# Reordering the work of five engines in an attention loop, and writing a row of maxima with four transfers of single numbers

## The edit

Auxiliary tasks are spread over a pair's eight units, and where each engine takes up its share of them moves, often ahead of the unit's own work. The two rotations on GpSimd are taken apart. The row of maxima is written by four transfers, one per tile, each of single numbers, so that queries stand in it in their own order; the matmul of maxima then takes 128 adjacent queries as weights instead of every fourth. SyncE's transfers follow the new order.

```diff
@@ -81,6 +81,7 @@
 MAXES = 4 * TB
 RING = 4
 FILLS = 10
+OUT_AT = (7, 12)
 LEAD = 3
 P_UP, V_UP = 1024.0, 1024.0
 
@@ -91,12 +92,12 @@
     at = {u: [] for u in range(UNITS)}
     for p in range(PAIRS):
         at[8 * p].append(("pr", 0, p + LEAD))
-        at[8 * p + 1].append(("pr", 1, p + LEAD))
-        at[8 * p + 2].append(("kl", p + LEAD))
+        at[8 * p + 3].append(("pr", 1, p + LEAD))
         at[8 * p + 5].append(("ot", p - 1))
+        at[8 * p + 6].append(("kl", p + LEAD))
     for g in range(PAIRS // 2):
         for n in range(2):
-            at[16 * g + 7 + n].append(("op", g - 1, n))
+            at[16 * g + OUT_AT[n]].append(("op", g - 1, n))
     return at
 
 
@@ -390,7 +391,7 @@
 
         def shifts(i, s):
 
-            return 16 * ((s // 2 if i is None else PAIRS * i + s // 2) + 1)
+            return 16 * TB * ((s // 2 if i is None else PAIRS * i + s // 2) + 1)
 
         def pair_count(i, r):
 
@@ -514,24 +515,24 @@
                 sp.dma_start(lat_st[:].bitcast(F32).rearrange("p z a t -> p z (a t)")[:, bass.ds(par, 1), :],
                              lat_dram[bass.ds(b, 1)].rearrange("b p n -> p b n")).then_inc(staged_l, 16)
 
+            def fill_part(i, r, w):
+
+                sp.wait_ge(s_eo, 2 * pair_count(i, r) + w + 1)
+                for x in range(2):
+                    for h in range(2):
+                        sp.dma_start(rows_f[RD + 32 * w:RD + 32 * (w + 1), r % 2, x, h],
+                                     turns[32 * (2 * x + h):32 * (2 * x + h + 1), 0, w]).then_inc(filled[r % 2], 16)
+
+            def fill_rest(i, r):
+
+                sp.wait_ge(s_kl, pair_count(i, r) + 1)
+                for h in range(2):
+                    sp.dma_start(rows_f[SPARE:RD, r % 2, 1, h], kl_f[h * KL:h * KL + QL]).then_inc(filled[r % 2], 16)
+                fill_part(i, r, 1)
+
             def fill(i, r):
-
-                done, z = filled[r % 2], r % 2
-                for w in range(2):
-                    sp.wait_ge(s_eo, 2 * pair_count(i, r) + w + 1)
-                    for x in range(2):
-                        for h in range(2):
-                            sp.dma_start(rows_f[RD + 32 * w:RD + 32 * (w + 1), z, x, h],
-                                         turns[32 * (2 * x + h):32 * (2 * x + h + 1), 0, w]).then_inc(done, 16)
-                    if w == 0:
-                        sp.wait_ge(s_kl, pair_count(i, r) + 1)
-                        for h in range(2):
-                            sp.dma_start(rows_f[SPARE:RD, z, 1, h], kl_f[h * KL:h * KL + QL]).then_inc(done, 16)
-
-            def prepare(i, p):
-                shift_row(i, 2 * p + 2)
-                fill(i, p + LEAD)
-                shift_row(i, 2 * p + 3)
+                fill_part(i, r, 0)
+                fill_rest(i, r)
 
             def fill_latents(i, s):
 
@@ -548,8 +549,9 @@
 
                 sp.wait_ge(s_max, (0 if i is None else UNITS * i) + TB * (s + 1))
                 at = TB * s % MAXES
-                sp.dma_start(qk[0:1, s % RING, 0, 1, :].bitcast(F32),
-                             nmax[:, at:at + TB].bitcast(F32)).then_inc(s_sh[s % 2], 16)
+                for q in range(TB):
+                    sp.dma_start(qk[0:1, s % RING, 0, 1, q * P:(q + 1) * P].bitcast(F32),
+                                 nmax[:, at + q:at + q + 1].bitcast(F32)).then_inc(s_sh[s % 2], 16)
 
             def store_latents(b):
                 sp.wait_ge(p_chi, b + 1)
@@ -589,21 +591,21 @@
                     sp.wait_ge(q, 16 * (i + 1))
                 sp.wait_ge(aux_done, aux_count(i, 0))
                 stage_latents((i + 1) % NB, (i + 1) % 2)
-                for p in range(4):
-                    prepare(i, p)
-                shift_row(i, 10)
-                sp.wait_ge(aux_done, aux_count(i, AUX_K[("pr", 1, PAIRS - 1)]))
-                stage_inputs((i + 1) % NB)
-                fill(i, PAIRS - 1)
-                shift_row(i, 11)
-                prepare(i, 5)
-                sp.wait_ge(staged_l, 16 * (i + 1))
-                fill_latents(i, H)
-                prepare(i, 6)
-                fill_latents(i, H + 1)
-                fill_latents(i, H + 2)
-                prepare(i, 7)
-                fill_latents(i, H + 3)
+                for p in range(PAIRS):
+                    shift_row(i, 2 * p + 2)
+                    if p == 4:
+                        sp.wait_ge(aux_done, aux_count(i, AUX_K[("pr", 1, PAIRS - 1)]))
+                        stage_inputs((i + 1) % NB)
+                    if p == 6:
+                        sp.wait_ge(staged_l, 16 * (i + 1))
+                        fill_latents(i, H)
+                    if p == 7:
+                        fill_latents(i, H + 2)
+                    fill_part(i, p + LEAD, 0)
+                    if p >= 6:
+                        fill_latents(i, H + 2 * p - 11)
+                    shift_row(i, 2 * p + 3)
+                    fill_rest(i, p + LEAD)
 
                 sp.dma_start(slots[bass.ds(i * (PADS * P), PADS * P)].rearrange("(s p) n -> p s n", p=P),
                              pad[:].unsqueeze(1).to_broadcast([P, PADS, XW])).then_inc(padded, 16)
@@ -797,7 +799,7 @@
                     pe.wait_ge(s_max, UNITS * i + k - 1)
                 elif k >= 2:
                     pe.wait_ge(s_max, k - 1)
-                pe.matmul(max_bank[q % 2][:], qk[:, s % RING, 0, 0, :].rearrange("k (p t) -> k t p", t=TB)[:, q, :], qk[:, s % RING, 1, 0, :],
+                pe.matmul(max_bank[q % 2][:], qk[:, s % RING, 0, 0, q * P:(q + 1) * P], qk[:, s % RING, 1, 0, :],
                           start=True, stop=True).then_inc(s_mm, 1)
 
             def score(i, w):
@@ -863,6 +865,7 @@
                 score(None, w)
             pe.wait_ge(m_ev, 4)
             pe.wait_ge(s_kl, LEAD)
+            pe.wait_ge(s_turn, 2 * LEAD)
             pe.wait_ge(spared, 4)
             pe.wait_ge(v_l, 1)
             with pe.Fori(0, NB) as i:
@@ -1281,18 +1284,22 @@
                                      op0=ALU.mult, op1=ALU.subtract).then_inc(v_l, 1)
             with dve.Fori(0, NB) as i:
                 for u in range(UNITS):
+                    p = u // 8
+                    if u % 8 == 3:
+                        turn(i, AUX_K[("pr", 0, p + LEAD)], ("pr", 0, p + LEAD))
+                    if u % 8 == 6:
+                        low_outputs(i, AUX_K[("ot", p - 1)], p - 1)
+                    if u % 16 == 13:
+                        gated(i, AUX_K[("op", u // 16 - 1, 1)], ("op", u // 16 - 1, 1))
                     row_max(i, u + MAX_AHEAD)
-                    if u % TB in (0, 1):
-                        low_rows(i, u // TB + LEAD, 1 - u % TB)
-                    for t in (AUX_AT[u - 1] if u > 0 else ()):
-                        if t[0] == "pr":
-                            turn(i, AUX_K[t], t)
-                        if t[0] == "op":
-                            gated(i, AUX_K[t], t)
-                    if u % 8 == 6:
-                        low_outputs(i, AUX_K[("ot", u // 8 - 1)], u // 8 - 1)
+                    if u % TB in (1, 2):
+                        low_rows(i, u // TB + LEAD, 2 - u % TB)
                     if u % TB == TB - 1:
                         normalise(i, u // TB)
+                    if u % 8 == 3:
+                        turn(i, AUX_K[("pr", 1, p + LEAD)], ("pr", 1, p + LEAD))
+                    if u % 16 == 8:
+                        gated(i, AUX_K[("op", u // 16 - 1, 0)], ("op", u // 16 - 1, 0))
 
             def second_statistics(first_b, last_b):
 
@@ -1621,14 +1628,15 @@
                 exponentials(None, u)
             with act.Fori(0, NB) as i:
                 for u in range(UNITS):
+                    if u % TB == 0:
+                        high_rows(i, u // TB + LEAD, 1)
+                    if u % 8 == 6:
+                        high_outputs(i, AUX_K[("ot", u // 8 - 1)], u // 8 - 1)
+                    if u % 8 == 7:
+                        key_latents(i, AUX_K[("kl", u // 8 + LEAD)], u // 8 + LEAD)
                     exponentials(i, u + AHEAD)
-                    if u % TB in (0, 1):
-                        high_rows(i, u // TB + LEAD, 1 - u % TB)
-                    if u % 8 == 3:
-                        r = u // 8 + LEAD
-                        key_latents(i, AUX_K[("kl", r)], r)
-                    if u % 8 == 5:
-                        high_outputs(i, AUX_K[("ot", u // 8 - 1)], u // 8 - 1)
+                    if u % TB == 0:
+                        high_rows(i, u // TB + LEAD, 0)
             high_outputs(NB, 0, -1)
 
 
@@ -1760,11 +1768,10 @@
             split_inputs(3)
             inverse_norms(1)
 
-            def rotate(i, r):
+            def rotate(i, r, w):
 
                 pool.wait_ge(s_turn, 2 * pair_count(i, r) + 2)
-                pool.tensor_tensor(turns[:, 0, 0], turns[:, 0, 0], turns[:, 1, 0], ALU.subtract).then_inc(s_eo, 1)
-                pool.tensor_tensor(turns[:, 0, 1], turns[:, 0, 1], turns[:, 1, 1], ALU.add).then_inc(s_eo, 1)
```

(21 more changed lines are left out.)

## The computation

```python
c_q = _rmsnorm(x @ Wq_down, q_norm_w)
q = (c_q @ Wq_up).reshape(b, s, H, HD).transpose(0, 2, 1, 3)
q_rope = _apply_rope((x @ Wq_rope).reshape(b, s, H, RD), cos, sin)
c_kv = _rmsnorm(x @ Wkv_down, kv_norm_w)
k = (c_kv @ Wk_up).reshape(b, s, H, HD).transpose(0, 2, 1, 3)
v = (c_kv @ Wv_up).reshape(b, s, H, HD).transpose(0, 2, 1, 3)
k_rope = _apply_rope((x @ Wk_rope).reshape(b, s, H, RD), cos, sin)
scores = (einsum('bhqd,bhkd->bhqk', q, k) + einsum('bhqd,bhkd->bhqk', q_rope, k_rope)) * scale
out = einsum('bhqk,bhkd->bhqd', softmax(scores), v)
out = out.transpose(0, 2, 1, 3).reshape(b, s, H * HD) @ Wout
...
x = x + ga * attention(h)        # then a routed FFN of 16 experts on a second layer norm
```

## The kernel as it stood

| | |
|---|---|
| time, median of 3 runs | 1338.61 us (1335.23 to 1340.98) |
| the profiled execution's own time | 1328.42 us |
| its span | 1326.6 us |
| busy share of the span: PE, PEld, DVE, ACT, POOL | 75%, 60%, 58%, 43%, 51% |
| busy in the 100 us from 500 to 600: PE, DVE, ACT, POOL | 79.17, 52.49, 50.58, 52.08 us |
| granted TensorE clock in the 100 us stretches from 200 to 900 | 0.88 to 0.93 |
| chain that ended last | issue 31%, POOL 28%, PE 23%, DVE 10%, ACT 3% |

### Its profile

One profiled execution on the slowest core, in us unless ns is written; L12 is line 12 of the kernel. 1 busy time (PEld: TensorE's weight loads), 2 busy tenths in 40 slices (PEclk: granted clock), 3 DMA queues, 4 the chain that ended last, 5 costly groups with the idle time before them and its releaser, 6 DMA issues.

```text
span 1326.6 us, 23440 instructions
## 1 busy us (share of the span) xinstructions
PE 994.5 (75%) x7071; PEld 802.4 (60%) x7072; DVE 774.7 (58%) x1669; ACT 569.3 (43%) x1070; POOL 672.6 (51%) x677
## 2 busy tenths in 40 slices
PE   4666788786788797887796887796445959999960
PEld 3543566565566565665565665565435958999950
DVE  5665565564565564555664565665757745666647
ACT  1212564464464464455564455564012423444420
POOL 4332465464465465465565465465305763555544
PEclk9676998998998898888998888998557988999985
DMA  5642111122211121411211411221752233333335
GB/s 178 251 133 52 39 45 23 54 57 78 86 45 23 54 51 35 135 27 33 62 46 41 134 29 33 60 47 43 258 162 81 107 106 109 116 116 118 114 116 229
DMA packets 71086, 117.17 MB, mean 88 GB/s; under 512 B 21295, under 2 KB 46262, under 8 KB 68974
## 3 DMA queue, kind: packets, MB, share of 16 engines
q1 hardware_dynamic: 64070, 98.00, 25.1%
q0 software_dynamic: 6912, 17.84, 3.8%
HBM read 47.43 MB, written 41.16 MB: 67 GB/s over the span
## 4 chain that ended last, share of the span: by engine, by line
issue 31%; POOL 28%; PE 23%; DVE 10%; ACT 3%; DMA 2%; SPq 1%; POOLq 1%; DVEq 0%; ACTq 0%
POOL p_lo L1790 15%; POOL slots L1839 5%; PE bank L1046 5%; PE bank L672 4%; PE bank L673 3%; PE bank L674 3%; POOL turns L1766 3%; POOL xa L1776 2%; POOL turns L1767 2%; PE bank L1018 1%; PE bank L922 1%; ACT p_f L1599 1%; PE bank L899 1%; PE bank L800 1%; PE bank L825 1%
## 5 line engine op out<-in xcount | busy, mean ns | idle before, releaser
L1790 POOL TENSOR_TENSOR p_lo<-p_f,p_hi 128x512 f16<-128x512 f32 x259 | 314.3, 1219 | 191.7 <-ACT p_f L1599 190.2
L1594 ACT ACTIVATE p_hi<-bank,log_up 128x512 f16<-128x512 f32 x259 | 179.1, 691 | 380.4 <-PE bank L674 379.0
L1240 DVE TENSOR_REDUCE nmax<-bank 128x1 fp32r<-128x512 f32 x265 | 181.6, 686 | 173.9 <-PE bank L800 172.0
L1220 DVE TENSOR_TENSOR qk<-rows_f,qk 128x512 fp32r<-128x512 f32 (+1 forms) x134 | 132.2, 987 | 176.9 <-ACT qk L1586 176.3
L1599 ACT ACTIVATE p_f<-bank,log_up 128x512 f32<-128x512 f32 x259 | 178.3, 688 | 0.0
L800 PE MATMUL bank<-qk 128*128 128x512 f32 x265 | 162.5, 616 | 7.8 <-DVE nmax L1240 4.7
L825 PEld LDWEIGHTS bank<-vals,p_hi 128*128 128x128 f16 x2048 | 116.3, 101 | 83.4 <-issue 57.2
L825 PE MATMUL bank<-vals,p_hi 128*128 x2048 | 147.6, 200 | 16.8 <-POOL p_lo L1790 16.8
L825 PE MATMUL bank<-vals,p_lo 128*128 x1024 | 127.9, 198 | 0.0
L672 PE MATMUL bank<-h_st,wr_hi 128*128 128x512 f32 x140 | 68.9, 492 | 77.9 <-DVE turns L1214 67.8
L672 PE MATMUL bank<-qk 128*128 128x512 f32 x259 | 108.2, 418 | 0.7 <-issue 0.4
(11 more groups left out here) (233 smaller groups left out, 2288.7 us busy)
## 6 DMA issues: line engine op xcount, KB each, us to landing
rows_f<-turns SPq DMA_DIRECT2D x280, 64.0 KB, 2.0
slots<-pad SPq DMA_DIRECT2D x4, 2880.0 KB, 11.6
h<-slots SPq DMA_DIRECT2D x80, 144.0 KB, 2.1
w_hi<-parts SPq DMA_DIRECT2D x16, 512.0 KB, 8.7
rows_f<-kl_f SPq DMA_DIRECT2D x70, 96.0 KB, 2.4
w_raw<-in_w SPq DMA_DIRECT2D x4, 1408.0 KB, 11.4
h_st<-h_dram SPq DMA_DIRECT2D x4, 1024.0 KB, 6.9
qk<-lat_st SPq DMA_DIRECT2D x20, 192.0 KB, 3.4
```

The lines of the kernel that those rows point to most:

```text
L1220: dve.tensor_tensor(qk[rows, s % RING, x, 1, :], rows_f[rows, (s // 2) % 2, x, s % 2, :], qk[rows, s % RING, x, 0, :].bitcast(F32), ALU.su ...
L1240: dve.tensor_reduce(nmax[:, k % MAXES:k % MAXES + 1], max_bank[q % 2][:], AX_X, ALU.max, negate=True)\
L1594: act.activation(p_hi[:, u % TB, :], score_bank[u % 2][:], ACT.Exp, bias=log_up[:, 0:1], scale=SCALE)
L1790: pool.tensor_tensor(p_lo[:, u % TB, :], p_f[:, u % 2, :], p_hi[:, u % TB, :], ALU.subtract).then_inc(s_pl, 1)
```

## On the chip

| | before | after |
|---|---|---|
| median of 10 runs | 1332.6 us | 1118.11 us |
| range | 1328.57 to 1340.98 | 1114.6 to 1123.08 |
| span of the profiled execution | 1326.6 us | 1116.1 us |

A forecast was written before the change was run, and what follows sets the result against it. The prediction took PE's queue, busy about 80% of the time in the loop, to bound the kernel. It summed 1338.6 - 95 (waits) - 5 (clock) - 15 (weights) + 15 (transfers) to about 1239 us, between 1175 and 1295.

The forecast's parts named there:

- What bounds the kernel: In the loop of 64 heads: PE through its queue, about 80% busy, DVE, ACT and POOL near 52% each.
- How much of it comes back: PE's waits in the loop, 157 us over 64 heads: about 60% expected back, 95 us.
- The clock: PE's clock, 0.88 to 0.93 of full, should rise a little with fewer pauses: 5 us saved.
- Why VectorE was late: DVE reaches the evacuation late because it stands behind a maximum or a row waiting for ACT; no separate size.
- The split of the rotations: The two back-to-back rotations on POOL are split; counted within the 95 us of waits, no size of its own.
- The row: Row of maxima per head: adjacent queries save 15 us, four transfers in place of one cost 15 us.
- Adjacent weights: Weight load for the maxima: 0.12 us saved in 256 units, 31 us, about half on the path: 15 us.
- The four transfers: Row's issues of 0.52 us, four for one: row about 1.6 us later per head, mostly in time; 15 us charged.
- The slack: The row is asked for three units after the last maximum, some 5 us, so mostly in time.
- The rival of a row late at every head: Every head pays 1.6 us (100 us), only 52 us of waits return: about 1386 us; slower had chance 0.07.

## Afterwards

### Why the prediction was right in direction and too small by half

The main cause of the measured gain is the new order, not the row: with the row put back as before the kernel took 1111.8 us, 223 less than before and 6 less than the whole change. The order works by ending TensorE's waits for read-outs of its two auxiliary banks, 138.9 us in the loop before and none after. With so few pauses TensorE also spends little time at its lower clock.

Two terms of the forecast sum failed: the share of the waits that comes back, and the clock.

- **What bounds the kernel** was right: TensorE's queue, 80% busy, its waits made by engines at 52%. Scaling the waits of 450 us to the loop gave 157 us; the trace of the whole loop has 155.7.
- **How much of it comes back** failed. I took 60% of these waits, 95 us, on no row. The idle time of TensorE in the loop went from 162 us to 13 with the order alone, 149 us (both up to the loop's last matmul of maxima). The prediction itself had said why it could be nearly all: no engine was short of time. VectorE, ScalarE and GpSimd had 449, 425 and 434 us of work in a loop that now takes under 600.
- **The clock** was the worst-sized term: 5 us counted, for "fewer pauses", and about 51 measured. With the order alone the matmuls of the loop are the same, and TensorE's busy time fell from 641.9 us to 575.8, 66 us less, while the granted clock went from 0.90 to 0.97. Of the loop before, 156 us lay at the lower level, with TensorE busy in 126 of them; with the order alone 30 and 25. Half of the difference is 51 us. The other 15 us are by an estimate the run-outs of matmuls ahead of some 94 pauses that are gone, 0.16 us each (a matmul lasts 0.39 us and the next starts after 0.23). In the kernel before, after PE had stood for 2.82 us and again for 0.99 us, the following matmuls of 512 columns were 0.43 us apart where they are 0.23 at full clock:

```profile
533.00:539.00 6.00, 5.48 (x23) 4.10 (x23) 1.93 (x2) 1.52 (x4) 1.17 (x1) 0.50 1.08 378
539.30:545.00 5.70, 4.20 (x37) 2.99 (x36) 4.18 (x6) 2.69 (x5) 2.34 (x2) 1.00 0.53 180
```

  A granted clock of 0.50 is the 1.2 GHz level and 1.00 the 2.4 GHz one: TensorE was nearly always busy in the first 6 us, and did half the work. So a wait can cost twice: while it lasts, and in the slow matmuls behind it. How often it does is no fixed share of the idle time. With the whole change the loop had 40 us of idle time and 43 at the lower level; with the hand-over of the rotary rows put back in the new order it had 79 and 42, and only the old order, with 162, had 156. The Trainium skill says of the gate that the default is throttled and activity releases it (TensorE: Matmul & The Clock Gate, "Part 1: The HAM clock gate"); the two stretches above agree, in that the full level came back behind dense work.
- **Why VectorE was late** was named rightly in one half. The prediction said that it stands behind a maximum or behind a row waiting for ScalarE; the row was the half that cost. Moving only that hand-over in the old kernel, so that ScalarE rounds a row ahead of its exponential and VectorE takes it a unit later, gave 1205.0 us, 128 less, and cut the read-out waits to 43.2 us, though VectorE's waits for the matmul of maxima rose from 172.0 to 208.8 us. Putting only it back in the new kernel gave 1171.1, 53 more.
- **The rest of the order**, with the spread of the tasks in it, does as much or more. With the old hand-over but the tasks spread, the rotations split and SyncE's transfers in their new order, the kernel is 176 us faster than the old order with the same row part (1347.6 to 1171.1). 128 and 176 come to far more than the 223 of the whole order, so the parts overlap: each ends much of the same waits. No run has the spread alone, so how the 176 us divide is open.
- **The split of the rotations** was named and not priced. With both back to back in the new order the kernel took 1150.3 us, 32 more, and TensorE waited 45.3 us for the low probabilities in place of 4.1.
- **The row** was forecast to come out at nothing, and cost 6 us. Adjacent weights were set at 15 us and gave 13.5: TensorE's busy time fell by 26 us (581.5 to 555.6) and its idle time rose by 12, so "about half on the path" was right. The four transfers were set at 15 us and cost 20, but not in the way forecast, a row 1.6 us later at each head and mostly in time. Three long waits near the start of a batch, behind the large store of padding on the same queue, make 19.9 of the 23.5 us of waits for the row; one transfer leaves 1.6. So 15 was near by luck. The slack was also misjudged: three units were taken as some 5 us and were 9.4 on average (804 us for 256 units). In the old order the same part costs 12.8 us (1347.6 against 1334.9). The rival of a row late at every head, 100 us, did not come.

The sum that would have held: 1332.6 - 149 (idle) - 67 (busy time, of it 51 for the clock) + 20 (transfers) - 13.5 (weights) = 1123, 5 us above the measured 1118. Most of that is in the profiles: the profiled execution of the kernel before, 1328.4 us, lay 4 us under the median.

### What to carry to other kernels

When no engine is near its limit and one idles in short waits, ask which instruction of another engine stands in front of the wanted one, and move that one first: here a few lines moved gave 128 of 1333 us. Then look whether tasks that share a buffer are crowded. If nearly all waits can go, count the time that TensorE is busy at the lower clock too, and halve what will go: here 126 us fell to 25, worth 51. Before buying a faster operand layout with more transfers, price both: 13.5 us saved did not pay for 20 us of waits. Price the transfers where the queue is fullest, not at their median.

### What the runs showed of the hardware

- A load of 128x128 f32 weights whose columns lie four numbers apart took 0.309 us (median of 265), an adjacent one 0.191. At half clock there is little between them (0.32 us against 0.33 for an adjacent load, at 537 us of the trace before). The Trainium skill (SBUF — State Buffer, "Door 1: The DMA port swizzle") says of SBUF's lines of 16 bytes that full bandwidth needs at least two hits on a line, and also that a stride is free up to 4 f32. At exactly 4 every number stands on a line of its own: the measurement agrees with the first and not with the second, for this load at full clock.
- SyncE's queue issued the row's transfers at a median of 0.52 us (four numbers per partition) and 0.60 us (single numbers). After the change single issues took up to 1.87 us, four of them once took 3.81 us, and PE's exact score began 1.5 us after the last was issued:

```profile
399.12 3.81 SPq L553 DMA_DIRECT2D qk<-nmax  x4
...
404.42 0.47 PE L674 MATMUL bank<-qk 128*128 128x512 f32 x1 [0.55 <-issue]
```

- VectorE's subtraction of two SBUF operands (L1220, L1223) took 0.68 to 2.15 us, mean 0.99 before and 1.21 after, and the long ones lie beside GpSimd's work, as this pair after the change:

```profile
404.43 1.29 POOL L1783 TENSOR_TENSOR xa<-xa,y_gate 128x512 f32 x1
404.52 1.74 DVE L1223 TENSOR_TENSOR qk<-rows_f,qk 128x512 fp32r<-128x512 f32 x1
```

  The Trainium skill says that a VectorE instruction with two SBUF inputs contends with a GpSimd instruction that reads SBUF (SBUF — State Buffer, "Who interferes with whom"); the rows agree. With the fuller schedule the group's busy time rose from 132.2 to 161.9 us.
